# A graph network kernel: VectorE adds the nodes' own rows for two of three parts, and GpSimd's two late copies wait for the last exponents

### Which function is being tuned?

```python
ei = concatenate([edge_index, loops])                  # edges, and each node to itself
xp = (x @ W_gat).reshape(n, H, C)                      # H = 8, C = 32
alpha = leaky_relu(a_src[src] + a_dst[dst], 0.2)
m = segment_max(alpha, dst);  ea = exp(alpha - m[dst])
attn = ea / (segment_sum(ea, dst)[dst] + 1e-16)
out = segment_sum(xp[src] * attn[..., None], dst)      # loops add own row times own weight
out = out.mean(axis=1) + bias_gat
h = layer_norm(out + x); ff = relu(h @ w1 + b1) @ w2 + b2
return layer_norm(ff + h)
```

### Which lines change?

GpSimd waits for `diffs_ready` of group 25 (the last group's `exponents`) ahead of its copies of group 24. In the second and third part of the nodes, VectorE adds `xs_self` into `zs` after scaling them, and TensorE turns `zs` alone, with one matmul for each half of a tile where it had two. The first part stays as it was.

```diff
             late = G16 - 2
             pool.wait_ge(m_taken, late + 1)
+            pool.wait_ge(diffs_ready, G16)
             for half in range(2):
                 pool.wait_ge(scanned1, 4 * late + 2 * half + 2)
...
                     dve.tensor_tensor(zs[:, some], node_sums[:, some, :, 0:C], over_n(e[:, 0, of], n), ALU.mult)
-                    dve.tensor_tensor(xs_self[:, some], hn[:, some, :].unsqueeze(2).to_broadcast([P, n, HEADS, C]),
-                                      over_n(e[:, 1, of], n), ALU.mult).then_inc(scaled1, 1)
+                    ins = dve.tensor_tensor(xs_self[:, some], hn[:, some, :].unsqueeze(2).to_broadcast([P, n, HEADS, C]),
+                                            over_n(e[:, 1, of], n), ALU.mult)
+                    if k >= 1:
+                        step(ins)
+                        ins = dve.tensor_tensor(zs[:, some], zs[:, some], xs_self[:, some], ALU.add)
+                    ins.then_inc(scaled1, 1)
...
-                        pe.matmul(to, of[0], ident_s[:], start=True, stop=False)
-                        ins = pe.matmul(to, of[1], ident_s[:], start=False, stop=True)
+                        ins = pe.matmul(to, of[0], ident_s[:], start=True, stop=a >= thirds[1].start)
+                        if a < thirds[1].start:
+                            ins = pe.matmul(to, of[1], ident_s[:], start=False, stop=True)
```

### Where does the old version spend its time?

The page is one execution under the profiler, slowest core; times in us unless marked ns, Lnnn a source line. Parts: engine busy times, 40 slices in busy tenths (PEclk is TensorE's granted clock), DMA queues, the critical chain, the costliest instruction groups (busy, mean ns, idle before and its releaser), DMA issues.

```text
span 1396.5 us, 13561 instructions
## 1 busy us (share of the span) xinstructions
PE 629.2 (45%) x4173; PEld 274.2 (20%) x4173; DVE 1091.8 (78%) x1218; ACT 716.4 (51%) x1166; POOL 947.4 (68%) x945
## 2 busy tenths in 40 slices
PE   6229999999999999999110000000000000000086
PEld 5213333333333333333000000000000000000085
DVE  9617999999999999999433887777788777779175
ACT  0024555555555565554101577667677666766031
POOL 0777777777777777771577777777777777774340
PEclk9999999999999999999555555555555555555596
DMA  9031111211112112110112144344433433444320
GB/s 295 11 87 25 39 39 40 47 40 39 40 40 47 39 40 43 36 39 20 23 27 63 35 132 147 98 133 148 147 129 102 148 129 102 147 147 152 90 61 12
DMA packets 74609, 111.05 MB, mean 80 GB/s; under 512 B 41761, under 2 KB 61261, under 8 KB 71210
## 3 DMA queue, kind: packets, MB, share of 16 engines
q1 hardware_dynamic: 44154, 88.50, 17.7%
q0 software_dynamic: 30384, 21.69, 9.8%
HBM read 34.78 MB, written 75.45 MB: 79 GB/s over the span
## 4 chain that ended last, share of the span: by engine, by line
POOL 32%; issue 23%; PE 22%; DVE 17%; ACT 3%; DMA 2%; POOLq 0%; DVEq 0%; ACTq 0%; SPq 0%
POOL area_b L399 27%; PE banks L1232 9%; DVE area_b L591 6%; PE banks L1242 4%; PE banks L1212 2%; DVE area_b L570 2%; POOL at_starts L377 2%; PE banks L1190 1%; POOL agg L359 1%; POOL at_starts L390 1%; ACT area_a L916 1%; DVE area_b L572 1%; PE banks L1326 1%; DVE area_a L576 1%; DVE area_a L615 1%
## 5 line engine op out<-in xcount | busy, mean ns | idle before, releaser
L368 POOL DMA_INDIRECT area_a<-node_table,src_s x416 | 433.7, 1043 | 126.8 <-issue 119.5
L399 POOL DMA_INDIRECT area_b<-src_table,src_s x416 | 397.6, 956 | 126.8 <-issue 126.5
L591 DVE TENSOR_TENSOR area_b<-banks,area_b 128x1024 f32<-128x1024 f32 x312 | 370.4, 1215 | 17.6 <-PE banks L1232 14.2
L1232 PE MATMUL banks<-area_b 32*128 32x512 f32 x1248 | 290.7, 652 | 8.4 <-DVE area_b L591 5.5
L1311 PE MATMUL banks<-ident_s,chain_area 128*8 128x128 f32 x1 | 0.4, 377 | 576.8 <-DVE chain_area L785 576.8
L760 DVE TENSOR_TENSOR_SCAN area_b<-banks,area_b 128x1122 f32<-128x1122 f32 x100 | 241.2, 2474 | 0.9
L1079 ACT ACTIVATE area_a<-area_b 128x2112 f32<-128x2112 f32 x48 | 188.2, 3920 | 0.0
L1242 PE MATMUL banks<-area_b 128*32 128x512 f32 x1248 | 167.5, 610 | 0.0
L1057 ACT ACTIVATE banks<-area_e 128x1056 f32<-128x1056 f32 x104 | 107.0, 1045 | 48.7 <-DVE area_b L760 46.4
L936 ACT ACTIVATE area_b<-banks 128x512 f32<-128x512 f32 x104 | 61.5, 591 | 122.8 <-PE banks L1212 122.8
L1232 PEld LDWEIGHTS banks<-area_b 32*128 32x128 f32 x1248 | 94.2, 186 | 140.2 <-issue 50.5
(11 more groups left out here) (235 smaller groups left out, 1082.0 us busy)
## 6 DMA issues: line engine op xcount, KB each, us to landing
sums<-area_a SPq DMA_DIRECT2D x25, 2176.0 KB, 7.0
at_starts<-area_a SPq DMA_DIRECT2D x1, 6656.0 KB, 21.9
area_a<-node_table,src_s POOLq DMA_INDIRECT x416, 2.4
area_a<-at_starts SPq DMA_DIRECT2D x26, 256.0 KB
sums<-area_a SPq DMA_DIRECT2D x26, 256.0 KB, 2.1
area_b<-src_table,src_s POOLq DMA_INDIRECT x416
area_b<-emb SPq DMA_DIRECT2D x104, 20.0 KB
at_starts<-zero_f SPq DMA_DIRECT2D x1, 1664.0 KB, 10.0
```

What stands on the lines that cost most here:

```text
L368: pool.indirect_dma_start(xs_ring[:, c % AHEAD, j % TC, :], None, node_table0, bass.IndirectOffsetOnAxis(ap=src_s[:, j:j + 1], axis=0)).th ...
L399: pool.indirect_dma_start(rows1[:, g % SLOTS, j % 16, :], None, src_table1, bass.IndirectOffsetOnAxis(ap=src_s[:, j:j + 1], axis=0)).then_ ...
L591: dve.tensor_tensor(prod[:, c % 4, ORDER[o]], rep[:, n % 2], hid[:, c % 2, :].unsqueeze(1).to_broadcast([P, 2, CE]), ALU.mult).then_inc(pr ...
L1232: ins = pe.matmul(rep[:, n % 2, k, :], w_u[rows, slot, :], x_t[rows, c % 2, :], start=True, stop=True)
```

### How long did it take before?

| | before |
|---|---|
| median of three runs | 1399.86 us (1397.52 to 1401.16) |
| the profiled execution: its own time | 1398.31 us |
| its span | 1396.5 us |
| busy: VectorE, GpSimd, ScalarE, TensorE | 1091.8, 947.4, 716.4, 629.2 us |
| GpSimd's copies of group 24 | 1268.3 to 1276.2 us of the span |
| node stage of the second layer (from L820) | 1325.3 us to the end |

### Faster or slower?

About level: a run takes 0.32% less time than it did.

| | before | after |
|---|---|---|
| median, 20 runs each | 1400.46 us (1397.3 to 1401.59) | 1394.28 us (1391.21 to 1398.81) |
| ratio after to before | | 0.9968 (95% interval 0.9959 to 0.9977) |
| the profiled execution: its own time | 1398.31 us | 1393.16 us |
| its span | 1396.5 us | 1391.3 us |
| start of group 25's exponents to its tails' copy (L785; after: L786) | 25.12 us | 17.93 us |

The change is faster by 0.32%, 4.5 us by the ratio. The times after lie in two groups with nothing between: 11 runs from 1391.2 to 1394.4 us (mean 1393.2) and 9 from 1396.2 to 1398.8 us (mean 1397.8). So the ratio is a better measure of the gain than the difference of the medians, 6.2 us. The kernel before spread by 4.3 us too, with 4 of its 20 runs at 1397.3 to 1398.3 us and 16 at 1399.0 to 1401.6 us. The mean granted TensorE clock was 0.748 in the first group and 0.746 in the second.

What follows compares the result with a forecast made beforehand. Both places were taken to lie on the path that sets the end, with VectorE pacing the last group. 1399.9 - 7.2 (GpSimd's wait) + 1.5 (node stage) = 1394.2 us, range 1390.5 to 1397.8.

Steps and rivals of the forecast that it cites:

- the sum: Whole kernel: 1399.9 us less 7.2 us in the last group plus 1.5 us lost in the node stage, 1394.2 us.
- GpSimd's wait: Last group of edges: moving GpSimd's copies behind two stretched operations takes 4.10 + 3.82 - 0.44 - 0.29 = 7.2 us from VectorE's chain.
- the subtraction: Last group, VectorE, behind the scan: 3.82 us beside GpSimd's copies, 0.29 us the group before; expected unstretched after the wait.
- The rival: Last group: moved copies stall products and scans equally, returning 7.2 us; node stage loses 1.5; 1401.4 us, no separate chance.
- The copies ended 1.4 us later than before: Last group, GpSimd: moved copies were to end some 1.5 us later, still ahead of the last stores.
- The removed matmuls: Node stage, second and third part: 34 second matmuls go, at 20.1 us for 100, 6.8 us of TensorE.
- The additions on VectorE: Node stage: four additions, three of about 1.21 us and one about 1.48, with waits about 5.4 us.
- The third part's weights: Node stage: delayed by some 1.3 us, as the additions delay the first part's normalisation.
- The step that failed: Node stage as a whole: TensorE gets gaps instead of an earlier end; 1.5 us taken as lost.
- ScalarE's copies that stand behind the square roots: Node stage: ScalarE's fixed order passes VectorE's delays on to its copies of the turned rows.
- gaps would come and could take the clock with them: Node stage, TensorE: new gaps can lower its clock inside the third part; part at half clock loses 2 to 5 us.
- The 0.3 us that the prediction had as saved at full clock: Node stage: if TensorE kept full clock throughout, the change there would save 0.3 us.

### Why the sum came out, and which of its terms was off

The main cause of the gain is GpSimd's wait, and it was sized rightly. Before, the last group's scan and the operation behind it on VectorE took 4.10 and 3.82 us beside GpSimd's two copies, where the group before took 0.44 and 0.29 us; with the copies held behind them they take 0.44 and 0.29 us again. The prediction took 7.2 us for this. (It calls the second operation the subtraction; by the kernel's line it is an addition, and the sum stays as it is.) The stretch from that group's first operation to the copy of its tails fell from 25.12 to 17.93 us, which is 7.19 us, and it was 25.12 us again with the wait taken back out, and 17.93 to 17.95 us in the other kernels that had it. With the wait alone added to the kernel before, it took 1392.66 us against 1399.94 us, ratio 0.9949, which is 7.1 us. The Trainium skill, "SBUF — State Buffer", section "SBUF: two separate sides", has VectorE and GpSimd share a pair of ports under an exclusive lock, taken by a VectorE operation with two SBUF inputs only against a GpSimd operation that reads SBUF. The trace agrees: the two stretched operations read both operands from SBUF and each ended within 0.3 us of a copy's end.

The rival was that the moved copies would stall the last group's products and scans just as long. It fell: under the copies, with one operand in PSUM, the products took 1.23 and 1.20 us and the scan 2.49 us, and without them 1.20 and 2.49 us. The copies ended 1.4 us later than before, where the prediction had 1.5.

The removed matmuls (the second and third part have one for each half of a tile where they had two) were under-sized. The prediction took 34 matmuls at 20.1 us for 100, 6.8 us. But the 100 of that row are records, two for a matmul, and their durations overlap; TensorE issued these matmuls 0.22 us apart, one record pair each, so that 34 of them are 7.6 us. How much the error moved the 1.5 us can't be said, as the prediction doesn't show how it weighed that figure. Dropped with no additions in their place, they made the node stage (from its first operation to the first norm of the third part) 3.5 us shorter, not 7.6 (39.35 us against 42.83 us with GpSimd's wait alone).

The additions on VectorE, which bring the nodes' own rows into the scaled sums, were sized rightly. Three took 1.23 us and one 1.49 us; from the first product of the second part to the first part's norm VectorE took 7.05 us instead of 4.54 us, and in the third part 7.85 instead of 5.06 us, 5.3 us in all where the prediction had 5.4. The third part's weights began 1.29 us later in the node stage, where it had 1.3.

The step that failed is the one on the node stage as a whole: "I take 1.5 us lost", by way of ScalarE's copies that stand behind the square roots. That gaps would come and could take the clock with them was foreseen; the wait that makes the gap was another, and the loss was larger. The wait is TensorE's for the PSUM bank of the heads' products. That bank is free once the norm of the part before has read it, and this norm stands on VectorE behind the additions. In the profile of the change it opened a gap of 1.93 us in the second part, the granted clock fell from 1.00 (2.4 GHz) to 0.50 (1.2 GHz) some 1.5 us behind the gap, and the stage took 44.90 us instead of 42.46 us, 2.4 us lost. ScalarE's copies came forward as the longest wait, 2.03 us, only where the bank wait had been taken away.

The table has the time at half clock within the second and third part, read from the granted clock of each profile in stretches of 1 us, beside the length of the stage:

| kernel | at 0.50, from and to | node stage |
|---|---|---|
| before | none | 42.46 us |
| GpSimd's wait alone | none | 42.83 us |
| the change, 27 redundant matmuls in the two bank waits | none | 42.80 us |
| the change, second part's products in another bank | 1343.4 to 1353.7, 10 us | 42.73 us |
| the change without the additions (own rows left out) | 1342.8 to 1349.6, 7 us | 39.35 us |
| the change | 1339.4 to 1356.4, 17 us | 44.90 us |
| the node stage's change alone, without GpSimd's wait | 1351.3 to the stage's end, 21 us | 49.10 us |

One run separates the clock from the additions' length: with redundant matmuls in the two bank waits, the additions and the norms in their places, the clock stayed at 1.00 and the stage took 42.80 us. Another takes the bank wait away: with the second part's products in another bank the clock still fell, but was back before the third part's products, and the stage took 42.73 us. Both are what the stage takes with GpSimd's wait alone, 42.83 us. So the loss hangs on the bank wait and on how long the clock stays down behind it. The 0.3 us that the prediction had as saved at full clock can't be told from nothing, as the unchanged stage itself took 42.46 us in one profile and 42.83 us in another. The bank wait is not the only thing that brings the clock down: without the additions it fell too, with no wait over 0.58 us in the second part, and in the run with the node stage's change alone it fell before the third part's bank wait of 1.92 us and stayed down through it. The Trainium skill, "TensorE: Matmul & The Clock Gate", section "What's actually happening", has the clock set by how busy TensorE has been recently; these runs agree.

That the median of 1394.28 us met the 1394.2 us predicted is in part luck. The change has two groups of times, around 1393.2 and 1397.8 us, and the median fell at the edge of the lower with 11 runs of 20 in it. By the ratio the gain is 4.5 us, where the prediction had 5.7; what was given back is the difference to the 7.1 us of the wait alone, 2.6 us, not 1.5.

What parts the two groups is not shown, as no run of the upper one was profiled. The third part at half clock is the likely course, for three reasons: the run with the node stage's change alone shows that course and is 4.2 us longer in this stage; the mean clock of the upper group is lower, 0.746 against 0.748; and none of the ten runs of the kernels with filled waits or with another bank, both at full clock in the third part's products, took over 1392.4 us, where the change had nine of twenty above 1396 us. Against the bank wait as its only cause stands the kernel without the additions: it has no bank wait, and one of its six runs took 1396.45 us, 8 us over the others.

Three things stay open. The stretch from the last group's end to the gather of the head rows varied from 8.8 to 9.5 us between profiles with and without GpSimd's wait, so the 0.7 us by which it was shorter in the profile of the change is not put down to it. The two halves of the change do not add up: GpSimd's wait alone gained 7.1 us and the node stage's change alone lost 5.9 us (ratio 1.0042, 95% interval 1.0026 to 1.0058), while together they gained 4.5 us; where the clock falls differs between the two kernels with the node stage's change, but why the fall comes where it does was not found. And the kernels with filled gaps and with another bank had lower ratios (0.9928 and 0.9932) than the wait alone (0.9949), with overlapping intervals and from another series of runs on another chip; whether they are faster than it wasn't settled.

### What carries over to other kernels?

Look for single stretched instances of an operation (its median beside its maximum): here two operations of 0.4 and 0.3 us stood at 4 us each beside a copy on GpSimd, and letting the copy wait for them gave all of the gain (7.1 us alone, 4.5 us with the rest of the change). Before work is moved from TensorE to an engine that is busy, ask whose PSUM bank its results free: the shorter TensorE stage then waits for the longer one, here 1.9 us, and the clock fell behind that gap. A speed-up by fewer matmuls should be checked against the granted clock of the stretch, as the dropped work (7.6 us here) gave 3.5 us with the clock down for 7 us, and against the spread of many runs, as one profile shows only one course.

### What did the runs show of the hardware that was not expected?

- TensorE's clock fell to half some 1.5 us after the end of a gap of 1.93 us, though matmuls filled the time before the gap and behind it. In the run with the second part's bank moved it fell 2 us after the end of a gap of 2.03 us, and without the additions it fell with no single wait over 0.58 us in the second part.
- The same node stage lost the clock at 1339.4 us in one kernel's profile, in the second part, and at 1351.3 us in another's, ahead of the third; from there on the first had it back after 17 us and the second not within the stage, and the stages lay 4.2 us apart (44.90 and 49.10 us).
- GpSimd took 2.01 and 1.92 us instead of 1.00 us to issue an indirect gather while VectorE added two SBUF operands (1.23 us); beside its products with one operand in PSUM the issues kept their 1.00 us.
